# A graph attention and transformer kernel on 8 cores: the product of W and a with 128 columns, one load on another queue, more filling products and new instruction orders

### Which function is being tuned?

```python
def kernel(x, adj, W, a, beta, w_qkv, w_proj, b_proj, gamma, ln_beta):
    h = maximum(layernorm(x), 0)
    x = x + gat(h)                      # layer 0
    h = maximum(layernorm(x), 0)
    return x + transformer(h)           # layer 1

def gat(x):
    h = einsum('bnc,cf->bnf', x, W)
    s1, s2 = einsum('bnf,f->bn', h, a1), einsum('bnf,f->bn', h, a2)
    e = leaky_relu(s1[:, :, None] + s2[:, None, :], 0.2) * adj
    return elu(softmax(e) @ h + beta * h)

def transformer(x):                     # 8 heads of 32 channels
    q, k, v = split_heads(x @ w_qkv)
    attn = softmax(where(adj == 0, -inf, q @ k.T * 32 ** -0.5))
    o = merge_heads(attn @ v) @ w_proj + b_proj
    return o + layernorm(o) * gamma + ln_beta
```

### Which lines change?

The tile a_t has 128 columns for each half of W instead of two: VectorE clears it after the filler's tile, ScalarE writes its first two columns, and the product of W and a runs over all 128, of which the first two are read. The x of units 2 and 3 is loaded by ScalarE's queue, behind unit 0, and no longer by the SyncE queue. There are 46 filling products instead of 38. The banks and the lists of steps of all four compute engines are set anew; the arithmetic of the result is the same. The order in which a and W are turned is the same in the diff.

```diff
--- before.py
+++ after.py
@@ -63,7 +63,7 @@
         wx = sb("wx", [P, C, DS])
         wt = sb("wt", [P, C, D])
         a_rows = sb("a_rows", [2 * C, P])
-        a_t = sb("a_t", [P, 2 * C])
+        a_t = sb("a_t", [P, C, P])
         beta_one = sb("beta_one", [1, 1])
         ones = sb("ones", [1, P])
         beta_ident = sb("beta_ident", [P, P])
@@ -121,22 +121,22 @@
         banks = ctx.enter_context(nc.psum_tensor("banks", [P, 8, 512], F32))
 
 
-        WT, WA, BETA = (1, 2), 0, 3
-        Z0 = (2, 1, 2, None, 1, None, 4, None)
-        P0 = (0, 4, 1, None, 3, None, 1, None)
-        ATT0 = (0, 4, 4, None, 3, None, 2, None)
-        HW = (2, 3, 2, 3, 1, 3, 4, 3)
-        Z1 = (0, 0, 1, 4)
-        Q = (4, 0, 1, 4)
-        K = (0, 0, 3, 0)
-        V = (2, 3, 0, 0)
-        S = ((4, 5, 6, 7), (4, 5, 6, 7), (4, 5, 6, 7), (4, 5, 6, 7), (2, 3, 6, 7), (2, 3, 6, 7), (2, 3, 6, 7), (2, 3, 6, 7))
+        WT, WA, BETA = (1, 2), 0, 2
+        Z0 = (2, 1, 1, None, 3, None, 4, None)
+        P0 = (0, 1, 2, None, 4, None, 1, None)
+        ATT0 = (0, 1, 2, None, 4, None, 1, None)
+        HW = (1, 2, 1, 2, 3, 2, 4, 1)
+        Z1 = (1, 4, 0, 1)
+        Q = (1, 4, 3, 0)
+        K = (2, 5, 1, 0)
+        V = (1, 2, 4, 5)
+        S = ((2, 3, 6, 7), (2, 3, 6, 7), (4, 5, 6, 7), (4, 5, 6, 7), (2, 3, 6, 7), (2, 3, 6, 7), (2, 3, 6, 7), (2, 3, 6, 7))
         WINDOW = ((0, 2), (0, 2), (2, 2), (2, 2), (4, 2), (4, 2), (6, 2), (6, 2))
         S_COL = (0, 256, 0, 256, 0, 256, 0, 256)
-        PT = ((1, 1), (4, 5), (1, 5), (4, 1), (3, 6), (7, 5), (3, 5), (6, 1))
-        INV = (None, None, None, None, None, None, (5, 5), (3, 3))
-        AV = ((4, 4), (5, 5), (1, 1), (4, 4), (6, 6), (7, 7), (7, 7), (3, 1))
-        PROJ = (0, 1, 5, 4, 1, 2, 0, 2)
+        PT = ((1, 2), (0, 5), (4, 1), (2, 0), (5, 2), (3, 6), (7, 0), (6, 0))
+        INV = (None, None, None, None, None, None, (6, 6), (6, 7))
+        AV = ((5, 5), (2, 2), (1, 1), (0, 0), (0, 0), (5, 5), (6, 6), (5, 0))
+        PROJ = (4, 0, 4, 1, 1, 5, 1, 4)
 
         x_loaded = [sem(f"x_loaded{i}") for i in range(5)]
         w_loaded, a_loaded, adj_loaded, beta_loaded = sem("w_loaded"), sem("a_loaded"), sem("adj_loaded"), sem("beta_loaded")
@@ -144,7 +144,7 @@
             sem("wq_loaded"), sem("ln_loaded"), sem("ln_beta_loaded"), sem("bias_loaded"), sem("proj_loaded"))
         out_stored = sem("out_stored")
         warm_ready, ident_cleared, ident_ready, const_ready = sem("warm_ready"), sem("ident_cleared"), sem("ident_ready"), sem("const_ready")
-        bias_cleared, ones_ready = sem("bias_cleared"), sem("ones_ready")
+        bias_cleared, ones_ready, a_t_cleared = sem("bias_cleared"), sem("ones_ready"), sem("a_t_cleared")
         pick_steps, pick_ready = sem("pick_steps"), sem("pick_ready")
         beta_spread, beta_ready, ln_ready, mask_ready = sem("beta_spread"), sem("beta_ready"), sem("ln_ready"), sem("mask_ready")
         w_turned, wt_ready, a_turned, a_t_ready, wa_done, wx_ready = (
@@ -239,7 +239,6 @@
             sp.dma_start(wx[:, 0, 0:D], gat_w[0:P, :]).then_inc(w_loaded, 16)
             sp.dma_start(a_rows[:, :], gat_a.rearrange("(r p) o -> r (p o)", p=P)).then_inc(a_loaded, 16)
             sp.dma_start(unit(xs, 1), x_dram[:, 1, :]).then_inc(x_loaded[1], 16)
-            load_x(1)
             sp.dma_start(adj_sb[:, :], adj).then_inc(adj_loaded, 16)
             load_x(2)
             sp.dma_start(beta_one[:, :], row(gat_beta)).then_inc(beta_loaded, 16)
@@ -287,8 +286,8 @@
                 pe.wait_ge(a_t_ready, 1)
                 for c in range(C):
                     for f in range(C):
-                        mm = pe.matmul(banks[:, WA, 8 + 2 * c:10 + 2 * c], wt[:, f, c * P:(c + 1) * P],
-                                       a_t[:, :].rearrange("p (k f) -> p f k", f=C)[:, f, :], start=(f == 0), stop=(f == C - 1))
+                        mm = pe.matmul(banks[:, WA, P + c * P:P + (c + 1) * P], wt[:, f, c * P:(c + 1) * P], a_t[:, f, :],
+                                       start=(f == 0), stop=(f == C - 1))
                 mm.then_inc(wa_done, 1)
 
             def z0_turn(u, n):
@@ -455,139 +454,147 @@
             wa_product()
             z0_turn(0, 1)
             z0_turn(1, 1)
+            keep_warm(7, 3)
+            pe.wait_ge(h0_ready, 1)
             beta_spread_product()
+            pe.wait_ge(h0_ready, 2)
             gat_product(0)
             pe.wait_ge(beta_ready, 1)
             gat_product(1)
             s2_turn(0)
-            keep_warm(7, 4)
+            keep_warm(7, 5)
             s2_turn(1)
             pe.wait_ge(e0_ready, 1)
             z0_turn(2, 2)
-            keep_warm(7, 6)
+            keep_warm(7, 7)
             gat_product(2)
             pe.wait_ge(e0_ready, 2)
             gat_product(3)
+            p0_turn(0, 1)
             s2_turn(2)
             z0_turn(4, 2)
-            p0_turn(0, 1)
-            p0_turn(1, 1)
-            keep_warm(7, 2)
             s2_turn(3)
             att0(0, 1)
+            p0_turn(1, 1)
+            keep_warm(7, 3)
+            gat_product(4)
             att0(1, 1)
-            gat_product(4)
             pe.wait_ge(e0_ready, 4)
             gat_product(5)
             s2_turn(4)
-            keep_warm(7, 2)
-            pe.wait_ge(x1_ready, 2)
             z0_turn(6, 2)
             s2_turn(5)
             keep_warm(7, 5)
             gat_product(6)
-            pe.wait_ge(e0_ready, 6)
+            pe.wait_ge(x1_ready, 2)
             gat_product(7)
+            s2_turn(6)
             p0_turn(2, 2)
-            s2_turn(6)
-            z1_turn(0)
+            keep_warm(7, 1)
             s2_turn(7)
-            pe.wait_ge(e0_ready, 7)
+            keep_warm(7, 2)
             att0(2, 2)
             keep_warm(7, 3)
+            pe.wait_ge(e0_ready, 8)
+            z1_turn(0)
+            keep_warm(7, 1)
             p0_turn(4, 2)
+            att0(4, 2)
+            q_product(0)
+            pe.wait_ge(x1_ready, 4)
             k_product(0)
-            att0(4, 2)
-            pe.wait_ge(x1_ready, 4)
-            q_product(0)
-            p0_turn(6, 2)
+            pe.wait_ge(q_ready, 1)
             v_product(0)
-            pe.wait_ge(k_ready, 1)
+            pe.wait_ge(x1_ready, 6)
             z1_turn(1)
             scores(0, 2)
             pe.wait_ge(v_ready, 1)
+            p0_turn(6, 2)
+            q_product(1)
             att0(6, 2)
-            q_product(1)
             z1_turn(2)
+            k_product(1)
+            pe.wait_ge(masked_ready, 4)
             v_product(1)
-            pe.wait_ge(q_ready, 2)
-            k_product(1)
+            pe.wait_ge(x1_ready, 8)
+            p_turn(0, 0)
+            scores(2, 2)
+            pe.wait_ge(v_ready, 2)
+            p_turn(0, 1)
+            pe.wait_ge(p_t_ready, 1)
+            k_product(2)
+            p_turn(1, 0)
             q_product(2)
-            scores(2, 2)
-            pe.wait_ge(q_ready, 3)
-            p_turn(0, 0)
+            pe.wait_ge(k_ready, 3)
+            z1_turn(3)
+            pe.wait_ge(masked_ready, 8)
             v_product(2)
-            pe.wait_ge(p_t_ready, 1)
-            p_turn(0, 1)
-            k_product(2)
-            pe.wait_ge(masked_ready, 8)
-            p_turn(1, 0)
-            p_turn(1, 1)
+            av(0)
             scores(4, 2)
             pe.wait_ge(p_t_ready, 3)
-            av(0)
+            k_product(3)
+            pe.wait_ge(o_t_ready, 1)
+            p_turn(1, 1)
+            p_turn(2, 0)
+            p_turn(2, 1)
+            pe.wait_ge(k_ready, 4)
+            q_product(3)
+            pe.wait_ge(masked_ready, 12)
+            p_turn(3, 0)
+            pe.wait_ge(p_t_ready, 4)
+            bias_product(0)
+            proj(0)
+            pe.wait_ge(q_ready, 4)
+            p_turn(3, 1)
+            pe.wait_ge(p_t_ready, 6)
             av(1)
-            p_turn(2, 0)
-            pe.wait_ge(o_t_ready, 1)
-            z1_turn(3)
-            pe.wait_ge(o_t_ready, 2)
-            p_turn(2, 1)
-            pe.wait_ge(v_ready, 3)
-            bias_product(0)
-            pe.wait_ge(p_t_ready, 4)
-            bias_product(1)
-            proj(0)
-            pe.wait_ge(p_t_ready, 5)
-            bias_product(2)
-            proj(1)
-            q_product(3)
-            pe.wait_ge(y_ready, 1)
-            k_product(3)
-            pe.wait_ge(q_ready, 4)
-            p_turn(3, 0)
-            pe.wait_ge(y_ready, 2)
-            p_turn(3, 1)
-            scores(6, 2)
-            pe.wait_ge(p_t_dve_ready, 2)
             av(2)
             av(3)
+            pe.wait_ge(o_t_ready, 2)
+            scores(6, 2)
+            pe.wait_ge(o_t_ready, 4)
+            bias_product(1)
+            bias_product(2)
+            bias_product(3)
+            p_turn(4, 0)
+            proj(1)
+            proj(2)
+            pe.wait_ge(p_t_ready, 7)
             v_product(3)
-            pe.wait_ge(o_t_ready, 4)
-            bias_product(3)
-            bias_product(4)
```

(243 more changed lines are left out.)

28 lines of the change are left out of this document (14 added, 14 removed).

### What did one profiled run look like?

How to read it: one execution, slowest core, us unless ns; L and a number is a source line. 1 busy time by engine, 2 the same in 40 slices (tenths; PEclk the granted TensorE clock), 3 DMA queues, 4 the chain that set the end, 5 groups by cost and what they waited for, 6 DMA issues and landing times.

```text
span 79.7 us, 2112 instructions; the slowest of 8 cores (76.4 to 79.8 us)
## 1 busy us (share of the span) xinstructions
PE 73.0 (92%) x657; PEld 61.4 (77%) x657; DVE 59.2 (74%) x278; ACT 56.6 (71%) x209; POOL 53.6 (67%) x104
## 2 busy tenths in 40 slices
PE   4999999999999999999998999999999999999700
PEld 3669676786777698889997998899989988877400
DVE  0035732875992799999997698799979998596990
ACT  1440422699837716455999999999999999999510
POOL 5433299069999409996399957253999969939700
PEclk9999999999999999999999999999999999999996
DMA  0989983000000000000000000000020100120131
GB/s 7 230 191 239 257 284 134 9 0 0 0 8 8 0 4 0 0 0 8 0 0 0 0 0 0 12 0 0 0 70 8 66 0 0 62 78 0 66 134 67
DMA packets 3545, 3.87 MB, mean 49 GB/s; under 512 B 328, under 2 KB 3278, under 8 KB 3534
## 3 DMA queue, kind: packets, MB, share of 16 engines
q1 hardware_dynamic: 3246, 3.48, 15.7%
q10 hardware_dynamic: 288, 0.26, 1.0%
HBM read 2.69 MB, written 1.05 MB: 47 GB/s over the span
## 4 chain that ended last, share of the span: by engine, by line
PE 59%; DVE 16%; issue 8%; POOL 7%; ACT 5%; DVEq 0%; ACTq 0%; POOLq 0%
PE banks L398 10%; PE banks L345 9%; PE banks L441 9%; PE banks L422 5%; PE banks L447 5%; PE banks L311 5%; PE banks L388 4%; DVE p L903 4%; POOL wq_lo L1165 3%; PE banks L290 2%; PE banks L336 2%; DVE x L870 2%; ACT p L642 2%; PE banks L302 2%; DVE exp_h L865 2%
## 5 line engine op out<-in xcount | busy, mean ns | idle before, releaser
L675 ACT ACTIVATE p<-p,neg_max 128x128 f32<-128x128 f32 x64 | 25.0, 410 | 0.0
L903 DVE CUSTOM_DVE_ANT_0 p<-banks,mask_pos 128x128 f32<-128x128 f32 x64 | 14.2, 284 | 1.8 <-PE banks L388 1.8
L1206 POOL TENSOR_TENSOR p<-p,inv_sum 128x512 f32<-128x512 f32 x12 | 12.3, 1042 | 3.3 <-DVE inv_sum L925 3.3
L675 ACT ACTIVATION_READ_ACCUMULATOR p<-p,neg_max 128x1 f32 x64 | 13.5, 210 | 0.0
L311 PE MATMUL banks<-wx,h 128*128 128x258 f32 x32 | 9.8, 460 | 0.2
L345 PE MATMUL banks<-h_hi,wq_lo 128*128 128x256 f32 x32 | 9.7, 305 | 0.2 <-DVE h_lo L875 0.2
L1175 POOL TENSOR_TENSOR rstd<-var_eps,minus_half 128x1 f32<-128x1 f32 (+1 forms) x15 | 9.4, 628 | 0.6
L345 PE MATMUL banks<-h_lo,wq_hi 128*128 128x256 f32 x32 | 9.0, 282 | 0.0
L345 PE MATMUL banks<-h_hi,wq_hi 128*128 128x256 f32 x32 | 9.0, 282 | 0.0
L1195 POOL TENSOR_TENSOR xs<-x,lnb 128x256 f32<-128x256 f32 x8 | 5.7, 730 | 4.8 <-DVE x L870 4.8
L1171 POOL TENSOR_TENSOR var_eps<-moments,eps 128x1 f32<-128x1 f32 (+1 forms) x15 | 3.4, 230 | 8.1 <-DVE moments L824 8.0
(11 more groups left out here) (101 smaller groups left out, 191.6 us busy)
## 6 DMA issues: line engine op xcount, KB each, us to landing
out_dram<-exp_h SPq DMA_DIRECT2D x8, 128.0 KB, 1.7
xs<-in_x_dram SPq DMA_DIRECT2D x3, 256.0 KB, 6.4
wq<-in_L_gnn_w_qkv_dram SPq DMA_DIRECT2D x1, 768.0 KB, 9.4
wp<-in_L_gnn_w_proj_dram SPq DMA_DIRECT2D x1, 256.0 KB, 8.8
wx<-in_L_gnn_W_dram ACTq DMA_DIRECT2D x1, 128.0 KB, 2.5
wx<-in_L_gnn_W_dram SPq DMA_DIRECT2D x1, 128.0 KB, 2.9
xs<-in_x_dram ACTq DMA_DIRECT2D x1, 128.0 KB, 3.2
xs<-in_x_dram SPq DMA_DIRECT2D x1, 128.0 KB, 4.3
```

The costliest lines, as they stand in the source:

```text
L675: ins = act.activation(part, part, ACT.Exp, bias=neg_max[g][:, b, j, r:r + 1], scale=-1.0, accum_out=sums[g][:, b, j, r:r + 1])
L903: ins = dve.tensor_tensor_reduce(p[u % NBUF][:, j * HC + r, :], banks[:, S[u][r], S_COL[u] + j * N:S_COL[u] + (j + 1) * N], mask_pos[:, :] ...
L1206: pool.tensor_tensor(half, half, inv_sum[g][:, b, part, :].unsqueeze(2).broadcast_to([P, HC, N]), ALU.mult).then_inc(p_normed, 1)
```

### What were the times without the change?

| | |
|---|---|
| time, median of 3 | 82.22 us (81.98 to 82.35) |
| the profiled execution | 81.62 us |
| its span, slowest core | 79.8 us (cores 76.4 to 79.8) |
| busy: TensorE, VectorE, ScalarE, GpSimd | 92%, 74%, 71%, 67% |
| TensorE in the chain that ended last | 59% |
| filling products | 38 instructions, 7.4 us |
| product of W and a | 8 instructions, 2 columns each |

### What was expected?

Bounds: the front chain and TensorE's full stretch. Columns (+0.3 us at worst), h products (-1.8), transposes (about -0.3) and fillers (up to 0.6, about 0.3) left -0.9 to -1.5 us, mostly inherited: 80.9 us, range 79.6 to 82.5.

### Faster or slower?

Change in run time: +2.2%.

The kernel after took 85.01 us (median of four, 83.52 to 85.85) beside 82.28 us (median of four): slower, with a ratio of 1.022 (95% interval 1.015 to 1.029). The profiled execution took 83.52 us; its span is 81.7 us, 1.9 us above that of before, and its cores lie at 78.8 to 81.7 us (before 76.4 to 79.8).

What follows compares the result with a forecast made beforehand.

Steps and rivals of the forecast that it cites:

- the new orders may add or lose a few tenths: The saturated stretch from 50 to 75 us: new orders of the same products were to add or lose a few tenths.
- the full stretch from 50 to 75 us: TensorE is busy 24.97 of 25 us there, so nothing ends sooner unless it starts sooner or holds less.
- -1.8 us on the first h products: First products of h and W, 3.81 us at 9.40 us: expected at the higher level early enough, for -1.8 us.
- TensorE runs at its lower level until some time near 13 us: The front: TensorE was said to run at 1.2 of 2.4 GHz until near 13 us, although the granted clock reads 1.00.
- the chain ahead of the mark: Front chain through TensorE, ScalarE and VectorE: -0.9 to -1.5 us expected, with added fillers counted as cost.
- the second group's x is off the path: The second group's x was not waited for: its normalised rows are there at 10.14 us, turned only at 13.94 us.
- a full stretch inherits an earlier start: The saturated stretch, 50 to 75 us, holds the same products and should inherit most of the front chain's gain.

### Why was the prediction wrong?

The forecast was 80.9 us, 1.3 us faster; the kernel became slower by 2.2% (1.5 to 2.9%).

**The main cause is the new order of the steps.** Take the start of the h products of units 2 and 3 (h times W for the second group) as the mark. On the slowest core, the work behind it takes 65.1 us to the last instruction of VectorE, and took 62.3 us before: 2.8 us more. Of the seven other cores six show the same length within 0.1 us, and one 0.7 us less. The step of the prediction that failed was the one that gave this a few tenths: "the new orders may add or lose a few tenths". The row beside it, the full stretch from 50 to 75 us, says nothing of the order of the steps ahead of it. With the order go its PSUM banks; every run changed the two together, so which of them costs how much is open.

It is shown by doing the parts alone. With the 128 columns alone, in the old order, the kernel took 79.54 us, 2.8% less than before, and this length was 62.2 us. With the old order up to the first scores (the first product of q and k) and the new one behind them it was 63.5 us: the second part costs 1.35 us, 0.4 us of it behind TensorE's end. The new first part brings the first scores 20.55 us behind the mark and no longer 19.2: another 1.35 us. Together 2.7 of the 2.8 us. How the two parts share it is less certain: the reverse kernel, with the new order first and the old one behind, took 82.26 us (ratio to before 1.003) and had a length of 64.6 us on four cores and 63.7 to 64.1 on the others. It inherits the late first scores, but 1.0 us of its length arises behind them, where the two orders were joined.

**In the first part, about 0.7 us of it is one instruction held by another engine.** The leaky step of units 2 and 3 (the leaky ReLU of their scores) takes 0.43 us on VectorE before. After, GpSimd starts the low part of the k weights (1.28 us) 0.11 us ahead of it, and it takes 1.45 us. On the one core where VectorE came first it took 0.43 us, and the first scores came 0.7 us earlier. With GpSimd's step moved behind two norms (and another pair kept apart), the step was short on all cores, the first scores came 1.05 us earlier and the end 0.8 us; this counts the hold and the new place of GpSimd's step together. The Trainium skill, SBUF — State Buffer, section "SBUF: two separate sides", says that a VectorE instruction with two SBUF inputs and a GpSimd one that reads SBUF take a shared pair of ports exclusively, whoever starts first. The trace agrees: both of these inputs are in SBUF, and where VectorE was first, GpSimd's 1.27 us became 1.32 us there and up to 1.48 us on cores of other runs. What makes up the rest of the first part (0.3 us and more) was not taken apart. It holds more fillers, 2.63 us behind the mark and not 1.96, and no run undid them; putting the low part of the v weights back behind the norms did not help (ratio to before 1.015 with 1.008 to 1.023, no shorter length on most cores).

The second part was not taken down to a step. Its 1.0 us up to TensorE's end are idle time of TensorE, 1.39 us behind the first scores where the old order has 0.41.

**The gain from the 128 columns was right in kind and under-read in the trace.** The forecast of -1.8 us on the first h products came true on the slowest core (3.81 us before, 2.01 after), and with two columns put back in the kernel after they took 3.5 to 3.8 us on six cores. But "TensorE runs at its lower level until some time near 13 us" held only on the three cores like the slowest one. In the profile of before, the product of W and a takes 1.05 to 1.13 us on five cores and 1.86 on three, so the higher level (2.4 GHz) was already there on five; two of those lost it again and took 3.4 and 3.6 us for the h products. With two columns in the new order one core ran the product of W and a in 1.05 us, was then idle for 1.86 us, and had 3.69 us for the h products; another was idle for 0.22 us only and had 3.81. With 128 columns 47 of 48 cores, over six kernels, had these h products at the higher level, the idle time ahead of them up to 1.6 us at a stretch; the one that lost it had been idle for 1.95 us. With two columns it was 5 of 16. What 128 columns do is keep the level as well as bring it, and with them alone all cores start the next products at 12.1 to 13.3 us and no longer 12.0 to 15.3.

**The forecast for the chain ahead of the mark was -0.9 to -1.5 us, and it came to -0.84 on the slowest core.** There the level came only just in time. TensorE waited 0.39 us for a, and then ran the product of W and a in 2.07 us, the transposes in 1.06 and the three added fillers in 0.85, where the seven other cores have 1.16 to 1.36, 0.60 to 0.68 and 0.49. So the mark is at 14.4 us there, 1.1 us later than on the slowest core with the columns alone.

**That the second group's x is off the path was right on the slowest core, but not for good, and moving its load was not free.** With the 128 columns alone TensorE already waits 0.3 to 0.4 us for these rows on five cores. And that they were ready early was taken to mean that moving the load costs nothing. Through ScalarE's queue it comes in beside the x of unit 1, which is on the path: the statistics of unit 1 start at 5.0 to 6.1 us without the move and as late as 7.5 us with it. In the kernel with the old first part and the moved load, the h products of units 2 and 3 start at 13.0 to 14.3 us on seven cores and at 17.2 on one, and not at 12.1 to 13.3. In the kernel after, this load is not what made the slowest core slow: the statistics of its unit 1 start at 5.31 us, and TensorE waits for nothing between the turn of a and the first h products.

**That a full stretch inherits an earlier start was not enough.** It held with the columns alone, where the length behind the mark stayed as before. In the kernel after TensorE is busy 24.95 of 25 us from 50 to 75 us, 24.97 before. The same products were to be done, but between 20 and 35 us it was idle for 2.02 us and before for 0.55: what isn't done there is done later, in a stretch that looks full either way.

The sum for the slowest core: -2.0 us for the columns (mark at 13.3 us and not 15.3), +1.1 for the level that came late there, with the three fillers, +1.35 and +1.35 for the two parts of the order: +1.8 us, where the spans differ by 1.9.

### What carries over to other kernels?

Cut the time of such a kernel where its cores fall into lockstep, and compare the start and the rest by themselves: an order is judged by the length of the rest, which here repeated within 0.1 us on all cores of the kernel before and on seven of eight after, and not by how full its engines are in one stretch. Put parts that can be undone one by one into the kernel one by one: one part of this change was worth 2.8%, and the others took more than that away. When a list of GpSimd or VectorE is reordered, look for instructions of VectorE with two SBUF inputs that start within a GpSimd instruction.

### What did the runs show of the hardware?

- A VectorE instruction of 0.43 us took 1.44 us when a GpSimd instruction of 1.28 us had started 0.11 us ahead of it, and 0.43 us when it was itself ahead by 0.23 us. A difference of some tenths in the start thus decides over 0.7 us at the end, and cores of one program fall on either side.
- TensorE's rate can be at its higher level after 4.7 us and back at the lower one at 8.3 us, behind eight two-column instructions and 1.86 us of idle time. There the granted clock of the profile reads 0.50 and agrees. Where the level had not yet risen at all, it reads 1.00 although instructions take twice as long: on the slowest core of before, from 9.4 to 13.2 us, where eight h products took 3.81 us. The length of a known instruction (these products: 2.01 or 3.81 us) is the better clock there.
- A load of 256 KB on another queue, issued 0.3 us earlier, set back a load of 128 KB that was wanted first: over all cores, its first use came at 6.1 us at the latest without the move (two kernels), and at 7.5 us with it (six kernels).
